# A decoder layer on one core: two pairs of score banks in the first two passes, squares on ScalarE, sine products on GpSimd

**Trace summary.** The page is one execution under the profiler, slowest core; times in us unless marked ns, Lnnn a source line. Parts: engine busy times, 40 slices in busy tenths (PEclk is TensorE's granted clock), DMA queues, the critical chain, the costliest instruction groups (busy, mean ns, idle before and its releaser), DMA issues.

```text
span 325.8 us, 6491 instructions
## 1 busy us (share of the span) xinstructions
PE 273.7 (84%) x1992; PEld 147.5 (45%) x2014; DVE 254.6 (78%) x902; ACT 175.9 (54%) x309; POOL 189.6 (58%) x272
## 2 busy tenths in 40 slices
PE   3868777788988996998999999797999999897755
PEld 0656442223233453454544456332567544575333
DVE  7886779978898753399999998969898557778780
ACT  6495756236565688565477535635545677333220
POOL 9896844502331346755259884556374866885961
PEclk9999999899999999799999999979999999999797
DMA  6523145400340104520202250000000000000000
GB/s 201 144 67 103 45 136 156 146 2 0 79 122 2 51 0 136 114 96 1 52 0 97 51 113 20 1 5 0 4 16 14 6 2 3 0 18 16 1 17 18
DMA packets 19914, 16.74 MB, mean 51 GB/s; under 512 B 1732, under 2 KB 19300, under 8 KB 19880
## 3 DMA queue, kind: packets, MB, share of 16 engines
q1 hardware_dynamic: 19496, 15.80, 17.8%
q10 hardware_dynamic: 384, 0.52, 0.5%
HBM read 8.83 MB, written 7.34 MB: 50 GB/s over the span
## 4 chain that ended last, share of the span: by engine, by line
PE 49%; DVE 16%; issue 13%; POOL 11%; ACT 6%; DMA 2%; SPq 1%; DVEq 0%; ACTq 0%; POOLq 0%
PE pvp L1524 10%; PE mxp L1488 6%; DVE summed L1159 6%; PE stp L1504 5%; PE fnp L1450 3%; ACT probs L940 3%; POOL xc L696 2%; PE mxp L1450 2%; PE fnp L1629 2%; PE frp L1575 2%; DMA xc<-in_x 2%; PE frp L1593 2%; POOL space L802 1%; DVE rmax L1159 1%; PE fnp L1613 1%
## 5 line engine op out<-in xcount | busy, mean ns | idle before, releaser
L1159 DVE CUSTOM_DVE_ANT_0 summed<-mxp,causal 128x384 bf16<-128x384 f32 (+3 forms) x244 | 106.4, 482 | 15.3 <-PE mxp L1488 14.6
L940 ACT ACTIVATE probs<-stp 128x1024 f32<-128x1024 f32 (+2 forms) x96 | 84.6, 882 | 57.6 <-PE stp L1504 52.4
L1488 PE MATMUL mxp<-ks,qs 48*128 48x384 bf16 (+3 forms) x244 | 48.5, 302 | 9.6 <-DVE rmax L1159 8.4
L718 POOL TENSOR_SCALAR_AFFINE_SELECT probs<-probs 128x768 f32<-128x768 f32 x24 | 21.1, 879 | 50.1 <-ACT probs L940 50.1
L1524 PE MATMUL pvp<-probs,va 128*32 128x256 f32 (+3 forms) x576 | 45.2, 417 | 0.8 <-POOL probs L721 0.6
L1504 PE MATMUL stp<-qs,ks 50*128 50x256 bf16 (+3 forms) x288 | 37.2, 287 | 9.9 <-ACT probs L940 9.2
L1488 PEld LDWEIGHTS mxp<-ks,qs 48*128 48x128 bf16 x244 | 15.9, 94 | 45.0 <-DVE rmax L1159 31.1
L1504 PEld LDWEIGHTS stp<-qs,ks 50*128 50x128 bf16 x288 | 12.4, 94 | 30.4 <-ACT probs L940 20.7
L1524 PEld LDWEIGHTS pvp<-probs,va 128*32 128x32 f32 x576 | 14.1, 109 | 16.6 <-issue 10.1
L1159 DVE DVE_READ_ACCUMULATOR2_ANT rmax<- 128x1 f32 x256 | 21.2, 83 | 0.0
L1450 PE MATMUL fnp<-causal,identb 128*128 128x512 bf16 x49 | 16.3, 405 | 0.5 <-issue 0.3
(11 more groups left out here) (268 smaller groups left out, 618.6 us busy)
## 6 DMA issues: line engine op xcount, KB each, us to landing
parts_dram<-parts SPq DMA_DIRECT2D x8, 384.0 KB, 2.6
qs<-parts_dram SPq DMA_DIRECT2D x14, 192.0 KB, 3.5
ks<-parts_dram SPq DMA_DIRECT2D x14, 192.0 KB, 4.1
parts_dram<-parts SPq DMA_DIRECT2D x8, 256.0 KB, 3.0
xc<-in_x SPq DMA_DIRECT2D x4, 256.0 KB, 5.3
parts_dram<-parts SPq DMA_DIRECT2D x8, 128.0 KB, 3.0
out<-outr SPq DMA_DIRECT2D x6, 128.0 KB, 1.8
cos<-in_rope_cos ACTq DMA_DIRECT2D x1, 256.0 KB, 2.8
```

What stands on the lines that cost most here:

```text
L718: g.affine_select(out=m, in_=m, compare_op=ALU.is_ge, fill=0.0, base=0, pattern=[[0, 6], [1, P]], channel_multiplier=-1)
L940: nc.scalar.activation(probs[n % 2][:, at:at + 2 * pitch].rearrange("p (h q) -> p h q", h=2) [:, :, off:off + w], stp[:, :].rearrange("p ( ...
L1159: last = v.tensor_tensor_reduce(out=summed[:, r, e * w:(e + 1) * w], in0=max_bank(m, u)[:, e * w:(e + 1) * w], in1=causal[:, S - w:S], sca ...
L1488: last = mm(m0[:, e * w:(e + 1) * w], qs[rows, c, i * P:(i + 1) * P], ks[rows, c, 0:w], start=True, stop=True)
```

**Old kernel.**

| what | before |
|---|---|
| median of 3 runs | 327.43 us (326.47 to 333.35) |
| the profiled execution: time, span | 327.59 us, 325.8 us |
| TensorE (PE) busy | 273.7 us, 84% |
| VectorE (DVE) busy | 254.6 us, 78% |
| GpSimd (POOL) busy | 189.6 us, 58% |
| ScalarE (ACT) busy | 175.9 us, 54% |
| mean granted TensorE clock | 0.973 of full speed |
| chain that ended last | PE 49%, DVE 16%, issue 13%, POOL 11%, ACT 6% |

**Reference program.**

```
# x (4, 512, 128), ctx_768 (4, 32, 96)
x = x + attn(layernorm(x))
#   q = rope(x @ W_q); lat = layernorm(x @ W_dkv) * gamma + beta
#   k = rope(lat @ W_uk); v = lat @ W_uv        16 heads of 8, causal softmax, @ W_o
x = x + xattn(layernorm(x), ctx_768)            # 8 heads of 64, 32 keys
x = x + ffn(layernorm(x))
#   h = silu(q4(x) @ q4(w_gate).T) * (q4(x) @ q4(w_up).T);  q4(h) @ q4(w_down).T

rope(x): x1, x2 = halves of the 8;  [x1 * cos - x2 * sin, x1 * sin + x2 * cos]
layernorm(x) = (x - mean(x)) / sqrt(var(x) + 1e-5)
```

**Patch.** Score units with an odd number in passes 0 and 1 (12 of 24) use the pair `fnp` and not `stp`. ScalarE computes `sq2` from the PSUM bank of the rows, and `sq3` with its sum in one instruction for each 128 rows; before, GpSimd computed both squares and VectorE the sum. The bank of the rows is now released to TensorE by `sq2`, no longer by the copy ahead of it. Six of the eight products with the sine go from VectorE to GpSimd. `AT` has a new order for all steps, and there are 101 `busy` products instead of 124.

```diff
+TWO_PAIRS = 2
...
 AT = {
...
-    "sq2": [589, 633, 851, 897, 1179, 1222, 1322, 1330, 1483, 1496],
+    "sq2": [548, 573, 815, 881, 1140, 1166, 1282, 1333, 1451, 1456],
-    "sum3": [706, 811, 970, 1025, 1281, 1316, 1459, 1471, 1546, 1570],
+    "sum3": [680, 696, 946, 991, 1247, 1270, 1418, 1430, 1510, 1521],
-    "sin": [73, 134, 152, 214, 256, 572, 611, 829],
+    "sin": [178, 236, 272, 518, 540, 848],
...
+        def score_pair(at):
+            if SLOT_AT[SCORE_AT[at][0]][0] < TWO_PAIRS and at % 2:
+                return fnp, ("fn0", "fn1")
+            return stp, ("st0", "st1")
...
+        def times_sin(eng, ops, n):
+            wait(eng, "swapped_d", n + 1)
+            ops.tensor_tensor(turned[:, n % 2, 1, :], turned[:, n % 2, 1, :], sin[:, :], ALU.mult)\
+                .then_inc(s["sin_d"], 1)
...
 # GpSimd
+                if step == "sin":
+                    wait(pool, "sin_d", b + 2)
+                    times_sin(pool, g, b + 2)
-                if step == "sq2":
-                    pool.wait_ge(s["x1cT_d"], k + 1)
-                    wait(pool, "var2_mm", BEFORE[k])
-                    g.tensor_tensor(line(sq2, k), line(x1cT, k), line(x1cT, k), ALU.mult).then_inc(s["sq2_d"], 1)
-                if step == "sq3":
-                    pool.wait_ge(s["x2c_d"], k + 1)
-                    wait(pool, "sum3_d", BEFORE[k])
-                    x2 = cut(x2c, k)[:, :, 0:DM]
-                    g.tensor_tensor(cut(sq3, k), x2, x2, ALU.mult).then_inc(s["sq3_d"], 1)
...
 # ScalarE
-                                     stp[:, :].rearrange("p (h q) -> p h q", h=2)[:, :, 0:w], ACT.Exp, scale=SCALE)\
+                                     score_pair(i)[0][:, :].rearrange("p (h q) -> p h q", h=2)[:, :, 0:w], ACT.Exp, scale=SCALE)\
...
                 if step == "x1cT":
                     act.wait_ge(s["x1_mm"], k + 1)
                     wait(act, "sim_mm", BEFORE[k])
-                    wait(act, "sq2_d", BEFORE[k])
                     copy(line(x1cT, k), front(k)[:, 0:n * P]).then_inc(s["x1cT_d"], 1)
+                if step == "sq2":
+                    act.wait_ge(s["x1cT_d"], k + 1)
+                    wait(act, "var2_mm", BEFORE[k])
+                    nc.scalar.activation(line(sq2, k), front(k)[:, 0:n * P], ACT.Square).then_inc(s["sq2_d"], 1)
+                if step == "sum3":
+                    act.wait_ge(s["x2c_d"], k + 1)
+                    wait(act, "var3_d", BEFORE[k])
+                    for i in range(lo, lo + n):
+                        last = nc.scalar.activation(sq3[:, r, i, :], x2c[:, r, i, 0:DM], ACT.Square,
+                                                    accum_out=sum3[:, r, i, 0:1])
+                    last.then_inc(s["sum3_d"], 1)
...
 # VectorE
-                if step == "sin":
-                    dve.wait_ge(s["swapped_d"], b + 1)
-                    v.tensor_tensor(turned[:, b % 2, 1, :], turned[:, b % 2, 1, :], sin[:, :], ALU.mult)\
-                        .then_inc(s["sin_d"], 1)
+                if step == "sin0":
+                    times_sin(dve, v, b)
-                if step == "sum3":
-                    dve.wait_ge(s["sq3_d"], k + 1)
-                    wait(dve, "var3_d", BEFORE[k])
-                    v.tensor_reduce(line(sum3, k), cut(sq3, k), axis=AX.X, op=ALU.add).then_inc(s["sum3_d"], 1)
...
 # TensorE
-                for bank in ("st0", "st1"):
+                pair, halves = score_pair(at)
+                for bank in halves:
                     claim(bank, "probs_d", at + 1)
...
-                        last = mm(stp[:, 512 * r + to:512 * r + to + width], ks[rows, c, j * P:(j + 1) * P],
+                        last = mm(pair[:, 512 * r + to:512 * r + to + width], ks[rows, c, j * P:(j + 1) * P],
...
-                    m = claim_front(k, "x1cT_d", k + 1)
+                    m = claim_front(k, "sq2_d", k + 1)
...
                 if step == "var2_mm":
                     pe.wait_ge(s["sq2_d"], k + 1)
+                    pe.wait_ge(s["x1cT_d"], k + 1)
```

More of the change, by code:

```diff
@@ L82 @@
 AT = {
[L83 to L106, removed]
@@ L107 @@
-    "outw": [74],
-    "sq2": [589, 633, 851, 897, 1179, 1222, 1322, 1330, 1483, 1496],
-    "rstd2": [625, 663, 883, 941, 1232, 1240, 1344, 1391, 1504, 1513],
-    "xprob": [654, 696, 917, 977, 1249, 1268, 1379, 1414, 1520, 1530],
[4 rows of a table removed]
[L115 to L132, removed]
[4 rows of a table removed]
[L137 to L150, removed]
@@ L151 @@
-    "varl": [94, 129, 210, 566],
-    "cos": [61, 122, 141, 203, 218, 564, 602, 813],
-    "sin": [73, 134, 152, 214, 256, 572, 611, 829],
[L154 to L172, removed]
[8 rows of a table removed]
[L181 to L190, removed]
-    "sum3": [706, 811, 970, 1025, 1281, 1316, 1459, 1471, 1546, 1570],
-    "maxx": [699, 752, 956, 1019, 1274, 1311, 1446, 1456, 1542, 1553],
-    "scalex": [702, 759, 966, 1031, 1276, 1313, 1449, 1460, 1545, 1557],
@@ L194 @@
[L194 to L200, removed]
@@ L201 @@
-    "scaleh": [854, 901, 1073, 1132, 1367, 1411, 1536, 1551, 1615, 1623],
-    "reciph": [859, 902, 1076, 1138, 1371, 1413, 1539, 1565, 1618, 1625],
-    "exph": [877, 918, 1093, 1163, 1381, 1427, 1566, 1579, 1627, 1634],
-    "magh": [881, 924, 1094, 1168, 1388, 1431, 1577, 1587, 1630, 1638],
-    "sumh": [885, 929, 1099, 1181, 1396, 1433, 1581, 1592, 1633, 1640],
-    "out": [937, 993, 1205, 1258, 1437, 1494, 1622, 1629, 1651, 1658],
-    "xnT_mm": [35, 77, 133, 217],
-    "lat_mm": [62, 121, 185, 551],
@@ L209 @@
-    "latT_mm": [112, 156, 547, 795],
-    "rope_mm": [54, 118, 130, 197, 212, 559, 600, 809],
-    "v_mm": [140, 540, 788, 1141],
-    "set_mm": [27, 41, 46, 60, 67, 71, 90, 115, 124, 153, 173, 176, 184],
-    "sel_mm": [83, 84, 87, 89, 97, 99, 101, 102, 106, 107, 108, 109, 145, 148, 149, 150, 159, 160, 162, 163, 166, 167,
-        168, 170],
-    "max_mm": [178, 179, 181, 196, 201, 202, 204, 205, 209, 215, 216, 225, 228, 232, 240, 241, 243, 247, 249, 251,
[8 rows of a table removed]
-    "nrows_mm": [280, 366, 462, 579, 780, 957, 1066, 1246],
@@ L225 @@
-    "score": [300, 308, 318, 325, 334, 341, 348, 356, 363, 373, 384, 391, 406, 414, 423, 432, 439, 448, 456, 469, 477,
[8 rows of a table removed]
-    "turn": [436, 550, 664, 783, 978, 1151, 1259, 1443],
-    "attT_mm": [573, 620, 799, 863, 1162, 1200, 1284, 1293, 1453, 1462],
-    "x1_mm": [580, 627, 831, 890, 1172, 1211, 1314, 1321, 1473, 1476],
-    "var2_mm": [612, 653, 874, 919, 1226, 1233, 1337, 1377, 1495, 1506],
-    "sim": [587, 634, 842, 899, 1184, 1243, 1343, 1356, 1480, 1493],
-    "xprobT_mm": [666, 714, 938, 996, 1257, 1275, 1389, 1425, 1526, 1535],
@@ L240 @@
-    "x2_mm": [682, 724, 947, 1008, 1267, 1302, 1441, 1447, 1533, 1543],
-    "dqxT_mm": [746, 841, 1005, 1082, 1320, 1360, 1499, 1505, 1580, 1590],
-    "gate": [758, 852, 1017, 1090, 1326, 1372, 1509, 1514, 1591, 1595],
-    "up": [818, 884, 1037, 1107, 1347, 1399, 1524, 1528, 1601, 1607],
-    "dqhT_mm": [916, 975, 1153, 1230, 1415, 1455, 1603, 1613, 1645, 1650],
-    "down": [928, 986, 1177, 1253, 1428, 1484, 1614, 1621, 1649, 1657],
-    "busy": [11, 14, 18, 19, 23, 24, 28, 31, 32, 34, 38, 39, 139, 189, 190, 192, 193, 233, 235, 236, 238, 246, 255,
[6 rows of a table removed]
-}
@@ L254 @@
-IDLE_BANK = ["frp", "frp", "frp", "frp", "frp", "frp", "frp", "frp", "frp", "frp", "frp", "frp", "mx0", "frp",
[8 rows of a table removed]
+    "load_x": [18, 22, 24],
+    "load_ffn": [5],
+    "load_xattn": [9],
+    "load_out": [27],
+    "third_ones": [55],
+    "store_parts": [119, 153, 224, 287, 382, 576, 642, 896],
+    "stack_q": [136, 246, 361, 452, 614, 749, 933],
+    "stack_k": [180, 314, 366, 596, 619, 920, 945],
+    "place": [277, 375, 478, 604, 779, 941, 1051, 1243],
+    "store": [878, 939, 1174, 1237, 1411, 1466, 1592, 1599, 1622, 1626],
@@ new lines @@
+    "rstd1": [57, 74, 93],
+    "xc": [50, 84, 102],
+    "rstdl": [80, 167, 252, 506],
+    "sin": [178, 236, 272, 518, 540, 848],
+    "rope_sum": [189, 242, 285, 526, 547, 855],
+    "rest": [199, 255, 297, 554, 562, 876],
+    "low": [215, 279, 316, 569, 581, 889],
+    "mask": [323, 337, 349, 365, 408, 426, 440, 458, 533, 574, 591, 617, 655, 681, 726, 753, 833, 862, 916, 938, 989,
+        1020, 1056, 1077, 1085, 1105, 1118, 1130, 1149, 1156, 1182, 1186, 1274, 1292, 1315, 1331, 1350, 1367, 1395,
+        1404],
@@ new lines @@
+    "w_norm": [62],
+    "w_round": [129],
+    "w_dq": [143],
+    "va_zero": [39],
+    "zero_kx": [26],
+    "outw": [108],
+    "rstd2": [601, 608, 831, 924, 1200, 1227, 1312, 1342, 1468, 1472],
+    "xprob": [626, 641, 912, 943, 1221, 1245, 1322, 1378, 1491, 1493],
[3 rows of a table added]
+    "normx": [687, 712, 955, 1005, 1255, 1283, 1433, 1448, 1520, 1534],
+    "roundx": [716, 739, 973, 1044, 1269, 1302, 1455, 1463, 1537, 1553],
+    "dqx": [722, 743, 979, 1050, 1278, 1307, 1458, 1476, 1543, 1555],
+    "normh": [790, 870, 1068, 1135, 1343, 1388, 1506, 1549, 1585, 1596],
@@ new lines @@
```

(124 more changed lines are left out.)

**Predicted.** TensorE was taken to set the pace where the second pair acts, with VectorE becoming the floor after it. From 327.4 us, minus 5 (pair), minus 3 (moved work), plus 1.5 (later bank release): 321.0 us, 8 times in 10 between 314 and 328.

**Outcome.** Change in run time: -4.5%.

| what | before | changed |
|---|---|---|
| median | 327.03 us (326.47 to 333.35, 4 runs) | 315.12 us (310.36 to 317.67, 4 runs) |
| ratio | | 0.9545, 95% interval 0.9422 to 0.9667 |
| a second measurement | 326.18 us | 313.07 us, ratio 0.9592 (0.9499 to 0.9686) |
| span, mean granted clock of the profiled execution | 325.8 us, 0.973 | 312.3 us, 0.962 |
| PE, DVE, ACT, POOL busy | 273.7, 254.6, 175.9, 189.6 us | 270.7, 242.8, 180.0, 187.8 us |

The kernel is 4 to 5% faster.

What follows compares the result with a forecast made beforehand.

Steps and rivals of the forecast that it cites:

- TensorE waits for ScalarE at the scores; a second pair wins 5 us.: Where the second pair acts, scores wait for ScalarE to empty the only pair, 6.6 us of TensorE's queue; predicted gain 5 us.
- the wait for VectorE's maxima: TensorE waits 12.4 us for maxima where the second pair acts; predicted untouched, with some of the pair's gain turning into it.
- the floor: VectorE, busy 42.48 of 55 us where the second pair acts, was predicted to become the limit there.
- The moved work relieves VectorE of 8.3 us, worth 3, less 1.5 for the bank released later.: Sine products (4.8 us) and rows' sums of squares (some 3.5) leave VectorE: perhaps 3 us won, 1.5 lost to later bank release.
- the forecast 5 us: Predicted ScalarE cost of sixteen squares with a sum, each half as wide: perhaps 5 us.
- The 1.5 us for the bank: Front bank freed one ScalarE operation later, at most 0.4 us for each of ten rows, partly on the chain: 1.5 us lost.
- The sum: The prediction's total for the whole kernel: 327.4 - 5 - 3 + 1.5 = 321 us.
- Slower, if the scores hold banks that the unread products use.: Scores hold both fnp banks and squares precede exponentials; 12 odd score units each delaying half a us: about 333 us; slower, chance 0.10.

**Why the prediction was right on the side and wrong on the size.**

**The outcome and its cause.** The kernel went from 327.0 to 315.1 us (ratio 0.9545; 0.9592 when measured again), against a forecast of 321, or 2%: the gain is over twice the forecast, near the low end of the range. The main cause is that the new order of the steps, the second pair of score banks and the moved work fit one another; no part wins more than 0.55% by itself. Two ways of taking the change apart show it. Put in one after another, the second pair brought 0.55%, the new order a further 1.2% and the moved work a further 2.4% of the time before. Left out of the changed kernel (313.1 us) one at a time, the new order costs 23 us (336.4 us without it), the second pair 23.6 us (336.7 us without it) and the moved work 2.4%, some 8 us. The new order with one pair of banks and the work where it was took 341.5 us, the moved work alone 340.1 us.

What the order does is seen in VectorE. Before, it was busy 64.46 of 70.20 us in passes 4 and 5 and only 31.35 of 47.60 in passes 2 and 3. The new order spreads the maxima: they take VectorE 35.8, 16.8 and 32.0 us in passes 0 and 1, 2 and 3, 4 and 5 before, 26.5, 27.8 and 27.1 us now. Passes 4 and 5 take 58.8 to 61.6 us in every kernel with the new order, and 70.1 to 72.3 in every kernel with the old one. Most of that is work that passes 2 and 3 have taken over, though: with both pairs and the work where it was, the time from the first score to the end of pass 7 was 215.8 us in the old order and 213.9 in the new one (profiled at 325.9 us, where this kernel's executions ran from 319.1 to 327.8); with the moved work it was 225.8 and 208.1 us. So the evening out alone is a small gain, and that it is why the moved work pays in the new order is likely but not shown. It also puts passes 0 and 1 in a stage of 33.1 us, where scores follow one another so closely that one pair of banks cannot serve them: with one pair the same stage takes 57.9 us.

**"TensorE waits for ScalarE at the scores; a second pair wins 5 us."** The mechanism was right, the size was not. In the old order, with the unread products moved to a free bank, the second pair shortened passes 0 and 1 from 43.4 to 42.6 us and the kernel by 0.55% (0.05 to 1.06%), 1.8 us. The prediction said itself that some of the gain would turn into the wait for VectorE's maxima: much of it did (12.4 to 15.9 us), since VectorE was already busy 37.4 of 43.4 us. It called VectorE the floor, but TensorE itself was busy 49.21 of the 55 us it read, and 38.5 of those 43.4 us, so 5 us would have taken all or nearly all of TensorE's idle time. In the new order the same pair is worth over 20 us, because there the banks, not the maxima, are what ends the wait: with one pair TensorE's weight loads for scores waited 17.9 us for ScalarE, with two 4.9 us. That TensorE's matmuls behind a blocked score wait too is what the Trainium skill states ("PSUM — Partial Sum Buffer", "Engine vs sequencer instructions": matmuls start and complete in program order). The trace agrees: with one pair VectorE waited 27.7 us for matmuls of maxima while TensorE waited for ScalarE.

**"The moved work relieves VectorE of 8.3 us, worth 3, less 1.5 for the bank released later."** The prices of single instructions held: a square of a pair of rows took 382 ns, and VectorE was busy 242.8 us with the work moved and 250.3 without, both in the new order. The squares with a sum cost more than the forecast 5 us, since each is followed by a 190 ns read of the sum: 16 times 304 and 190 ns, 7.8 us. What the relief is worth was mis-sized both ways. In the new order it is worth 2.4% (0.9829 without, 0.9592 with it), some 8 us where the sum had 1.5 net, nearly all of VectorE's relief. In the old order it made the kernel slower by 4.7% (340.1 us), and 10.4 us of that loss sit in the stages where TensorE's clock fell to half, for 20 us at 65 us of the span and again at 130 us. The 1.5 us for the bank were never measured by themselves.
**The sum added a price for the banks and a price for the moved work, both read in the old order, and gave the new order nothing: this is the step that failed.** The order was named only as a risk. In its place the runs show that the order decides what the other two are worth: the second pair wins 0.55 to 1.5% in the old order and 6.1 to 7.2% in the new one, and the moved work, with both pairs, loses 3.8% and wins 2.4%. The hint was there: VectorE was busy 84.57 of 100 us from 125 to 225 us, and averaged over two stages that hid 66% in one and 92% in the next. That the forecast missed by no more than 6 us is in part luck: the banks, 1.8 us where the sum had 5, hid some of what the moved work (8 where it had 1.5) and the order (1.2%, some 4, where it had nothing) won above it.

**"Slower, if the scores hold banks that the unread products use."** That mechanism exists. With the pairs put into the kernel before and nothing else, the kernel was 1.5% slower; in its longest execution (339.4 us) products meant for idle time waited 5.2 us for ScalarE and the clock of passes 0 and 1 was 0.75. With those products in a free bank the loss was gone (0.9945). The change avoided it: its unread products in those passes go to `frp`, and its clock there is 1.00.

**The clock** is not the source of the gain: 0.973 on average before, 0.962 after. It is part of why the parts fail alone. With one pair and 24 more unread products the clock of passes 0 and 1 rose from 0.59 to 0.87 and the stage fell from 57.9 to 52.0 us, of 33.1 with two pairs; the kernel stayed at 335.4 us. What stays open: why the moved work in the old order sets off the fall at 65 us, to 0.50 for 20 us, where the kernel before had 0.73 and 0.93 in the 5 us on either side of 65 us and then full clock.

**What to carry to other kernels.**

When a change brings a buffer, a move of work and a new order together, do not sum prices taken in the old order: here each part alone was a loss or about half a per cent, and the whole won 4 to 5%. Look at the busy share of the engine that is the floor stage by stage, cut at comparable points of the work and not at round times; a stage at 92% next to one at 66% is where a new order has room, though here evening them out alone won only 1.2%. A part that loses in the old order may still pay in the new one: measure it in both. Before giving scratch banks a new owner, see what else writes to them, fillers too.
